# Token groups of a graph layer: the loop's slots rearranged, the last search of rows a group sooner, the last four groups with banks of their own

## The edit

- The heavy rows' search of the last four groups moves ahead: its numbering from slot 157 to 153, its fourth `next_eight`, behind which GpSimd gathers, from slot 165 to 160, its last `mend` from END + 6 to END + 1. The other searches move by a slot or two.
- The `spot` and `slots` steps of groups 0 to 6 come two slots later; TensorE takes spots ahead of the other token steps in a slot.
- Groups 9, 10 and 11 get tables of their own. Their x1 steps now are at slots END - 18, END - 10 and END - 4 (before: END - 15, END - 4 and END + 4).
- Groups 12 to 15 turn n ahead of END into the idle `adj_sb`, use the four banks of the chain and of one unit buffer for the linear layer and the turned m, and keep the turned m in `edge`. Their `lin` steps are one slot apart from END on; before they were three slots apart in the shared `rank_ps`.
- The small normalisation buffers `mv`, `sd`, `rs` and `shift` become rings of two.

```diff
@@ -108,12 +108,21 @@
 BIAS_PARTS = 3
 
 
-TOKEN_SETTLED = 10
 TOKEN_STEPS = {"n": -3, "turn_n": -2, "lin": 0, "x1": 1, "stats": 1, "std": 2, "scale": 3, "m": 4,
-               "turn_m": 10, "logits": 11, "keep_logits": 12, "top": 16, "pick": 17, "spot": 18, "slots": 19}
-TOKEN_STEPS_LATE = {"n": -3, "turn_n": -2, "lin": 0, "x1": 1, "stats": 1, "std": 1, "scale": 2, "m": 2,
-                    "turn_m": 3, "logits": 4, "keep_logits": 5, "top": 5, "pick": 5, "spot": 6, "slots": 7}
-LATE_PERIOD = 3
+               "turn_m": 10, "logits": 11, "keep_logits": 12, "top": 16, "pick": 17, "spot": 20, "slots": 21}
+TOKEN_STEPS_ENDING = {
+    9: {"n": -22, "turn_n": -21, "lin": -19, "x1": -18, "stats": -18, "std": -17, "scale": -16, "m": -15,
+        "turn_m": -12, "logits": -11, "keep_logits": -10, "top": -9, "pick": -7, "spot": -6, "slots": -5},
+    10: {"n": -16, "turn_n": -15, "lin": -11, "x1": -10, "stats": -10, "std": -9, "scale": -8, "m": -8,
+         "turn_m": -6, "logits": -4, "keep_logits": -3, "top": -3, "pick": -2, "spot": -1, "slots": 0},
+    11: {"n": -13, "turn_n": -9, "lin": -5, "x1": -4, "stats": -4, "std": -3, "scale": -2, "m": -1,
+         "turn_m": 0, "logits": 0, "keep_logits": 1, "top": 1, "pick": 1, "spot": 2, "slots": 2},
+}
+TOKEN_STEPS_LATE = {"lin": 0, "x1": 1, "stats": 1, "std": 1, "scale": 2, "m": 2, "turn_m": 3, "logits": 3,
+                    "keep_logits": 4, "top": 4, "pick": 4, "spot": 5, "slots": 5}
+LATE = 12
+LATE_TURNS = (-7, -3, -2, -1)
+NORM_RING = 2
 SLOT_RING = 4
 
 
@@ -354,10 +363,10 @@
             "p (k c) -> p k c", k=BIAS_PARTS)
         mT = sb("mT", [P, GT, P])
         st = sb("tok_st", [P, GT, 6])
-        mv = sb("tok_mv", [P, GT, 2])
-        sd = sb("tok_sd", [P, GT])
-        rs = sb("tok_rs", [P, GT])
-        shift = sb("tok_shift", [P, GT])
+        mv = sb("tok_mv", [P, NORM_RING, GT, 2])
+        sd = sb("tok_sd", [P, NORM_RING, GT])
+        rs = sb("tok_rs", [P, NORM_RING, GT])
+        shift = sb("tok_shift", [P, NORM_RING, GT])
         logit = sb("logit", [P, GT, E])
         top2 = sb("top2", [P, GT, TOP])
         pick = sb("pick", [P, GT, TOP], U32)
...
@@ -519,65 +528,80 @@
             return (PAIR * pair + k) * UNITS + u
 
         def flags_slot(p):
-            return heavy_slot(p, 1, 7) if p == LAST else heavy_slot(p, 2, 1)
+            return heavy_slot(p, 1, 3) if p == LAST else heavy_slot(p, 2, 0) if p == 0 else heavy_slot(p, 1, 3)
 
         def place_slot(p):
-            return heavy_slot(p, 1, 8) if p == LAST else heavy_slot(p, 2, 3)
+            return heavy_slot(p, 1, 5) if p == LAST else heavy_slot(p, 2, 2)
 
         def read_slot(p):
             return place_slot(p) + 1
 
         def choose_slot(p, a):
             if p == LAST:
-                return heavy_slot(p, 2, -2 if a < 4 else 0 if a < 8 else 1)
-            return heavy_slot(p, 2, 4 if a < 5 else 5 if a < 10 else 7)
+                return heavy_slot(p, 1, 8 if a < 8 else 9)
+            return heavy_slot(p, 2, 3 if a < 4 else 4 if a < 8 else 6 if a < 12 else 7)
 
         def number_slot(p):
-            return heavy_slot(p, 2, 3 if p == LAST else 8)
+            return heavy_slot(p, 1, 10) if p == LAST else heavy_slot(p, 2, 9)
 
         def names_slot(p):
             return number_slot(p) + 1
 
         def turn_slot(p, j):
-            return heavy_slot(p, 2, (5, 8, 9, 10)[j]) if p == LAST else heavy_slot(p, 3, (3, 5, 7, 8)[j])
+            return heavy_slot(p, 2, (4, 5, 8, 9)[j]) if p == LAST else heavy_slot(p, 3, (3, 6, 8, 9)[j])
 
         def score_slot(p):
-            return heavy_slot(p, 2, 6) if p == LAST else heavy_slot(p, 3, 1)
+            return heavy_slot(p, 2, 1) if p == LAST else heavy_slot(p, 3, 1)
 
         def next_slot(p, r):
             if p == LAST:
-                return heavy_slot(p, 2, (6, 7, 9, 11)[r])
-            return (heavy_slot(p, 3, 1), heavy_slot(p, 3, 4), heavy_slot(p, 3, 7), heavy_slot(p, 4, 1))[r]
+                return heavy_slot(p, 2, (1, 3, 5, 6)[r])
+            return (heavy_slot(p, 3, 2), heavy_slot(p, 3, 4), heavy_slot(p, 3, 7), heavy_slot(p, 4, 0))[r]
 
         def drop_slot(p, r):
             if p == LAST:
-                return heavy_slot(p, 2, (7, 8, 9)[r])
+                return heavy_slot(p, 2, (2, 4, 6)[r])
             return (heavy_slot(p, 3, 3), heavy_slot(p, 3, 6), heavy_slot(p, 3, 8))[r]
 
         def mark_slot(p, j):
-            return heavy_slot(p, 3 if p == LAST else 4, (3, 5, 7, 8)[j])
+            return heavy_slot(p, 3, (2, 4, 5, 9)[j]) if p == LAST else heavy_slot(p, 4, (3, 6, 8, 9)[j])
 
         def reduce_slot(p, part):
             if p == LAST:
-                return END + 4
-            return heavy_slot(p, 5, 1 if part < 2 else 3)
+                return heavy_slot(p, 3, 7)
+            return heavy_slot(p, 5, 3 if part < 2 else 4)
 
         def split_slot(p):
-            return END + 4 if p == LAST else heavy_slot(p, 5, 3)
+            return heavy_slot(p, 3, 8) if p == LAST else heavy_slot(p, 5, 4)
 
         def mend_slot(p, half):
-            return END + 5 + half if p == LAST else heavy_slot(p, 5, 4 + 2 * half)
+            if p == LAST:
+                return heavy_slot(p, 3, 9) if half == 0 else END + 1
+            return heavy_slot(p, 5, 5 + 2 * half)
 
         def token_slot(q, step):
-            if q < TOKEN_SETTLED:
-                return (q + 5) * UNITS + 6 + TOKEN_STEPS[step]
-            if q == TOKEN_SETTLED:
-                base = (q + 5) * UNITS + 6
-                if TOKEN_STEPS[step] <= TOKEN_STEPS["m"]:
-                    return base + TOKEN_STEPS[step]
-                return base + 3 + TOKEN_STEPS_LATE[step]
-            first = END + 3 if q == TOKEN_SETTLED + 1 else END + 6 + LATE_PERIOD * (q - TOKEN_SETTLED - 2)
-            return first + TOKEN_STEPS_LATE[step]
+            if q >= LATE and step in ("n", "turn_n"):
+                return END + LATE_TURNS[q - LATE] - (1 if step == "n" else 0)
+            if q >= LATE:
+                return END + q - LATE + TOKEN_STEPS_LATE[step]
+            if q in TOKEN_STEPS_ENDING:
+                return END + TOKEN_STEPS_ENDING[q][step]
+            sooner = 2 if q in (7, 8) and step in ("spot", "slots") else 0
+            return (q + 5) * UNITS + 6 + TOKEN_STEPS[step] - sooner
+
+        def late_bank(q):
+            return chain_ps[:, q - LATE, :] if q < LATE + 2 else unit_ps[LAST_UNITS][:, q - LATE - 2, :]
+
+        def token_bank(q):
+            return late_bank(q) if q >= LATE else rank_ps[:]
+
+        def turned_n(q):
+            return adj_sb[:, q - LATE, :].bitcast(F32) if q >= LATE else nT[:].rearrange("p a i -> p (a i)")
+
+        def turned_m(q):
+            if q < LATE:
+                return mT[:].rearrange("p a i -> p (a i)")
+            return edge[:, 2 * (q - LATE):2 * (q - LATE) + 2, :].rearrange("p r i -> p (r i)").bitcast(F32)
 
         SLOTS_ALL = token_slot(GROUPS - 1, "slots") + 1
 
...
@@ -611,8 +637,8 @@
                 misc_turns += [("turn", p, j) for j in range(PAIR) if now == turn_slot(p, j)]
                 misc_turns += [("mark", p, j) for j in range(PAIR) if now == mark_slot(p, j)]
             for step in ("turn_n", "turn_m", "lin"):
-                rank_turns += [(step, q) for q in range(GROUPS) if now == token_slot(q, step)]
-            for step in ("logits", "spot"):
+                rank_turns += [(step, q) for q in range(GROUPS if step == "turn_n" else LATE) if now == token_slot(q, step)]
+            for step in ("spot", "logits"):
                 misc_turns += [(step, q) for q in range(GROUPS) if now == token_slot(q, step)]
 
         def units_done_through(q):
@@ -908,30 +934,38 @@
                     pe.wait_ge(scaled_W, 1)
                     pe.wait_ge(bias_in, 16 * BIAS_PARTS)
                     pe.wait_ge(pool_ready, 6)
-                await_rank("lin", q)
+                if q < LATE:
+                    await_rank("lin", q)
+                elif q < LATE + 2:
+                    pe.wait_ge(chain_used, GROUPS)
+                else:
+                    pe.wait_ge(unit_used, by_dve["unit", END - 1] + 1)
                 pe.wait_ge(nT_ready, q + 1)
                 pe.wait_ge(mended, 2 * (q // PAIR) + q % PAIR // 2 + 1)
-                t_.matmul(rank_ps[:].rearrange("p (a c) -> p a c", a=GT), bias_ones[:],
+                t_.matmul(token_bank(q).rearrange("p (a c) -> p a c", a=GT), bias_ones[:],
                           bias[:].unsqueeze(1).to_broadcast([BIAS_PARTS, GT, C]), start=True, stop=False)
                 for a in range(GT):
-                    dst = rank_ps[:, a * C:(a + 1) * C]
-                    t_.matmul(dst, nT[:, a, :], W_sb[:, 0, :], start=False, stop=False)
+                    dst = token_bank(q)[:, a * C:(a + 1) * C]
+                    t_.matmul(dst, turned_n(q)[:, a * P:(a + 1) * P], W_sb[:, 0, :], start=False, stop=False)
```

(64 more changed lines are left out.)

## The computation

```
n = layernorm(x)                                     # (8, 1024, 128)
idx, valid = first 25 neighbours of each node        # adj: (8, 1024, 1024)
agg = max over valid idx of n[idx]                   # and 0 where fewer than 25
x = x + relu(concat([n, agg]) @ W + b)
m = layernorm(x)
logits = m @ gate_w + gate_b                         # 16 experts
vals, which = top_k(logits, 2);  weight = softmax(vals)
moe = sum over the 2 of weight * (relu(m @ w1[e] + b1[e]) @ w2[e] + b2[e])
x = x + layernorm(m + moe) * gamma + beta
```

## Where the time went without the edit

| | |
|---|---|
| median of 3 runs | 1070.74 us (1070.56 to 1071.88) |
| the profiled execution's own time | 1074.33 us |
| its span in the profile | 1072.2 us |
| busy in the span | PE 838.4, PEld 481.2, DVE 786.8, ACT 557.7, POOL 402.9 us |

### One profiled run, no edit

One profiled execution on the slowest core, in us unless ns is written; L12 is line 12 of the kernel. 1 busy time (PEld: TensorE's weight loads), 2 busy tenths in 40 slices (PEclk: granted clock), 3 DMA queues, 4 the chain that ended last, 5 costly groups with the idle time before them and its releaser, 6 DMA issues. The chain is left out here.

```text
span 1072.2 us, 17159 instructions
## 1 busy us (share of the span) xinstructions
PE 838.4 (78%) x4909; PEld 481.2 (45%) x4909; DVE 786.8 (73%) x2008; ACT 557.7 (52%) x1273; POOL 402.9 (38%) x386
## 2 busy tenths in 40 slices
PE   4888889979899979899998878866108888888452
PEld 1333334434435435345444343545108877877110
DVE  4567689877698887798877977654816777766398
ACT  5464644744655744755763435432106555555386
POOL 0000000630012684303376024765726777777100
PEclk9899999989999989999998999856559999999697
DMA  6453122322112322221231011551213333332573
GB/s 211 141 162 113 60 99 79 96 64 79 60 62 87 100 84 67 77 101 60 77 83 42 4 37 28 134 160 41 83 32 94 105 103 102 105 100 88 168 214 104
DMA packets 97120, 99.36 MB, mean 93 GB/s; under 512 B 12857, under 2 KB 71362, under 8 KB 96898
## 3 DMA queue, kind: packets, MB, share of 16 engines
q1 hardware_dynamic: 81682, 70.22, 22.3%
q0 software_dynamic: 12480, 26.63, 7.8%
q10 hardware_dynamic: 2864, 1.39, 0.5%
HBM read 70.72 MB, written 27.48 MB: 92 GB/s over the span
## 5 line engine op out<-in xcount | busy, mean ns | idle before, releaser
L1242 DVE TENSOR_TENSOR best<-unit_ps,best 128x1024 f32<-128x1024 f32 x144 | 175.8, 1221 | 107.5 <-PE unit_ps L856 104.6
L1051 ACT ACTIVATE chain_ps<-chain_ps 128x512 f32<-128x512 f32 x288 | 163.4, 582 | 147.1 <-PE chain_ps L825 146.3
L723 POOL DMA_INDIRECT rows_in<-token_rows,slot x128 | 138.0, 1078 | 136.6 <-DVE slot L1444 100.0
L855 PE MATMUL unit_ps<-shared,parts 128*128 128x512 f16 x448 | 173.9, 388 | 8.6 <-DVE best L1242 5.7
L856 PE MATMUL unit_ps<-shared,parts 128*128 128x512 f16 x448 | 173.3, 387 | 0.0
L710 POOL DMA_INDIRECT heavy_got<-scaled_table,heavy_nbr x100 | 115.8, 1158 | 147.3 <-DVE heavy_nbr L1323 118.0
L1927 POOL DMA_INDIRECT chosen_rows<-o_sb,target x144 | 144.4, 1003 | 67.5 <-DVE o_sb L2034 34.0
L814 PE MATMUL chain_ps<-shared,parts 128*128 128x512 f16 x320 | 126.8, 396 | 10.7 <-ACT chain_ps L1051 9.6
L815 PE MATMUL chain_ps<-shared,parts 128*128 128x512 f16 x320 | 126.5, 395 | 0.0
L1992 ACT ACTIVATE hT<-h_ps,params_at 128x128 f32<-128x128 f32 x288 | 82.4, 369 | 71.8 <-PE h_ps L1953 71.8
L1006 ACT CAST shared<-rank_ps 128x512 f16<-128x512 f32 x120 | 70.9, 591 | 90.3 <-PE rank_ps L790 88.2
(11 more groups left out here) (183 smaller groups left out, 1319.6 us busy)
## 6 DMA issues: line engine op xcount, KB each, us to landing
adj_sb<-in_adj_t SPq DMA_DIRECT2D x31, 1024.0 KB, 5.3
x_in<-rows_in SPq DMA_DIRECT2D x144, 65.0 KB
got<-chosen_rows SPq DMA_DIRECT2D x31, 256.0 KB, 3.2
scaled_table<-n_next SPq DMA_DIRECT2D x8, 512.0 KB, 3.2
out<-y SPq DMA_DIRECT2D x16, 256.0 KB, 2.2
chosen_rows<-o_sb,target POOLq DMA_INDIRECT x144, 2.3
rows_in<-token_rows,slot POOLq DMA_INDIRECT x128, 2.4
shared<-in_L_ffn_w SPq DMA_DIRECT2D x1, 2048.0 KB, 10.1
```

The source lines that it names most:

```text
L723: pool.indirect_dma_start(out=rows_in, in_=m_all[:, q * GT + a, :], in_offset=None, out_offset=bass.IndirectOffsetOnAxis(ap=slot[:, q % SL ...
L855: t_.matmul(dst, parts[:, h, HI, run, :], m, start=(run == runs[0]), stop=False)
L1051: s_.activation(chain_ps[:, bank, :], chain_ps[:, bank, :], ACT.Relu).then_inc(relued, 1)
L1242: v.tensor_tensor(mine, unit_ps[n % 2][:], mine, ALU.max).then_inc(unit_used, 1)
```

## On the chip

The edit saved 3.2% of the run time.

The kernel takes 1037.38 us (median of four executions, of which three lie between 1035.96 and 1037.94 us) against 1071.31 us in the runs beside it: ratio 0.9676, 95% interval 0.9656 to 0.9696. A fourth execution took 4575.52 us and is left out of the ratio; it left no profile, so its cause is open. The profiled execution of after took 1037.94 us with a span of 1035.8 us. That of before, at 1074.33 us, is 3.0 us above its median, so differences between the two profiles are a little larger than those of the times.

A forecast was written before the change was run, and what follows sets the result against it. The prediction took TensorE to bound the loop up to about 698 us and GpSimd's scatters the tail behind it; 1070.7 - 23 (tail) - 7 (loop) = 1041 us, with a range of 1026 to 1056.

The forecast's parts named there:

- That GpSimd bounds the tail: Behind the loop: GpSimd's scatters, 1.26 us each and about 10 us a group, end the stage, last one issued at 783.95.
- the size, 23 us: Behind the loop: last scatter near 761 instead of 783.95, last slots ready near 745 and holding nobody back; gives 23 us.
- That the gathers sooner are what frees it: GpSimd behind the loop: 25 gathers, five slots of about 4 us sooner, end near 668; eight groups of scatters follow, 81 us.
- That the last groups would come 7 to 8 us apart, their last slots near 745: Token groups behind the loop: with banks of their own, 7 to 8 us apart, VectorE's own work, instead of about 12.
- That 23.5 us of TensorE waiting in front of the product behind the choice of experts (the spots) were the loop's lost time: In the loop: TensorE waited 23.5 us there, nine times; two slots more of room remove most of the loop's waits.
- The 7 us that were counted for the loop: In the loop: net gain of 7 us from less TensorE waiting, after VectorE's bound and two more groups' token work.
- 5.6 us for heavy places: In the loop: TensorE's wait for heavy places, 5.6 us, counted with the 23.5 us that more room would mostly remove.
- The way to the other side: In the loop: steps added ahead of END wait for late inputs, lengthening it 25 us or more; about 1076 us; slower 0.07.

## Review

### Why the prediction was right, and where its reasons were not

The forecast was 1041 us, 1026 to 1056, faster with a chance of 0.90; 1037.38 us was measured against 1071.31 (ratio 0.9676, interval 0.9656 to 0.9696).

**The main cause.** GpSimd's single line of indirect transfers ends the first stage, and the change let it finish 38 us sooner in the profile (last scatter at 746.00 us, was 783.95). Eight more transfers at its end, at 1.26 us each, made the kernel 10.7 us slower by the ratios (1048.90 us), and the experts begin 11.7 to 12.7 us behind its last instruction in three kernels: before, after and this one. Two things bring it forward.

The first is the loop. It ends 13.0 us sooner: 3.4 us by an earlier start that is no shown effect of the change, 18.3 us less up to the twelfth group, 8.7 us more over the last four, into which work was moved. The largest part is an edit that the printed part of the diff leaves out: the count of degrees, a small TensorE product in a bank that several steps share in turn, stands three slots sooner. With this alone in a kernel's first twelve groups their stretch went from 452.1 to 440.1 us. Of these 12.0 us, 4.8 were less waiting of TensorE, and 7.2 the same 2313 matmuls running faster: before, TensorE waited 2.8 us in front of this product in two of the groups, and the granted clock was 0.57 and 0.62 in the 4 us behind these waits. With the degrees and the spots (the product behind the choice of experts) moved and nothing else the kernel took 1058.83 us (ratio 0.9859, 0.9822 to 0.9896), 15 us of the gain, and the tail stayed as it was.

The second is the tail, from the last group's maxima to the last scatter, 25.0 us shorter. The slots that GpSimd waits for last were ready 62.7 us behind the last maxima before and 28.4 us after; eight more scatters then stand behind that wait. The mend, groups 9 to 11 and the shared bank no longer stand in front of these slots: each of the three, put back, made the tail 8.4 to 14.1 us longer.

**No part is worth much when taken out alone.** With the last four groups on the shared bank the kernel took 1041.73 us, with groups 9 to 11 in their old slots 1041.20 us, with the last search in its old slots 1037.87 us, with the first three pairs' searches in theirs 1041.10 us. By the medians that is 4.4, 3.8, 0.5 and 3.7 us more than the change, by the ratios 4.9, 6.7, 2.0 and 4.7; only for groups 9 to 11 does the ratio's interval not overlap with that of the change. The parts are no sum. With groups 9 to 11 or the last search put back, the loop got shorter by most of what the tail lost; with the shared bank, GpSimd's 10 us a group hid most of the groups' 12 us.

**That GpSimd bounds the tail** held, and the size, 23 us, came out near: the tail shortened by 25.0 us. The size is in part luck, as the next step shows.

**That the gathers sooner are what frees it** failed. The forecast let the gathers' end carry the 23 us, with GpSimd waiting little behind it. They ended 37 us sooner (650.2 us, was 687.3), where the forecast had 20 for their move and 7 for the loop, and GpSimd still waited 12.0 us for slots behind them, about as long as before (12.2): the slots set its end, and by these waits the gathers could have ended up to 12 us later. With the search back in its old place the gathers began 12.5 us later and the tail was 10.0 us longer, as the slots last waited for came 10 us later behind the mend; but the loop ended 7.9 us sooner, and the time was the same within the noise. The step took the search's move as free, and it isn't: with the search ahead, the loop's last four groups took 7.8 us longer, with 4 matmuls more, but a granted clock of 0.93 instead of 0.98.

**That the last groups would come 7 to 8 us apart, their last slots near 745** failed in size: slots were ready at 702.71 and last at 715.33, 4.2 us apart. For the last three groups it made no difference, as GpSimd was already behind; the first of the four is the one that it waited for.

**That 23.5 us of TensorE waiting in front of the product behind the choice of experts (the spots) were the loop's lost time** failed. Two slots more for the spots alone made the kernel slower, 1076.92 us (ratio 1.0055, 1.0035 to 1.0074), since the spots then met the degrees in their shared bank (13.9 us of waiting). Where the degrees had also been moved, the spots' wait fell from 25.7 to 4.3 us and the loop's first twelve groups got 1.2 us shorter. The 7 us that were counted for the loop were 13.0, or 9.6 without the earlier start, so that this term came near is luck: it came from the degrees' product, which the forecast doesn't name. The forecast did name its wait, 5.6 us for heavy places, in two of the loop's groups. In these two groups lie 9.0 of the 12.0 us that the degrees' move gave, more than the wait itself, since a stretch at about half the clock went with each. The forecast had no term for this.

**The way to the other side**, work ahead of END lengthening the loop, is real but smaller than priced: over the last four groups 7.8 us for the search and 8.7 us for groups 9 to 11, each measured by putting it back, and 8.7 us net in the change, against the 25 us that would have eaten the gain.

**On the 12 us behind GpSimd's last instruction.** The page of after gives 2.4 us from issue to landing for these scatters, so landing can be a part of it; the rest was not separated. The Trainium skill (Perfetto Trace Analysis, section "DMA Instruction — SWDGE (GPSIMD)") says that the profiler's end of such an instruction is when its descriptors are generated, not when the data have moved. The trace agrees as far as it goes: the row ends after 0.96 us, the landing is put at 2.4.

### What to carry to other kernels

Ask of a wait of 20 us on a busy engine what would hold that engine next before counting it: taking the waits of one product away was worth 1 us here, and moving another small product by three slots in the order of a shared bank was worth 12. Compare the busy time of the same number of matmuls as well as the waits: more than half of these 12 us were matmuls that ran at a higher granted clock. When several parts of a change clear the way for one slow queue, price the queue (transfers times 1.26 us, behind the last wait) and not the parts, and read the work that moves ahead as a cost of the stage that takes it.

### What was unexpected in the hardware

A short wait of TensorE in the loop went with a loss beyond its length. Before, a wait of 2.81 us that ended at 279.88 us was followed by 4 us at a granted clock of 0.57, between stretches at 1.00; with the wait gone the clock stayed at 1.00 there.

The linear layers of groups 13 and 14, placed right behind the loop, run at TensorE's full clock (1.00 from 680 to 684 us and from 686 to 689); those of groups 12 and 15, each behind a wait of TensorE of more than 2 us, in part don't. In the timeline of TensorE after, the same product on the same shape:

```profile
681.72 0.39 PE L949 MATMUL chain_ps<-W_sb,adj_sb 128*128 128x128 f32 x2
...
693.96 0.63 PE L949 MATMUL unit_ps<-W_sb,adj_sb 128*128 128x128 f32 x2
```

Group 13's took 0.39 us a pair. Group 15's, behind 2.86 us with TensorE idle before 691.65, took 0.63 at a granted clock of 0.58 (692 to 696 us). From 720 to 760 us, with TensorE idle, the granted clock was 0.50, the level of 1.2 GHz; from 780 to 800 us, in the experts, 1.00, the level of 2.4 GHz.
